# One burst of probability products per step in a streaming cross-attention kernel, with its waits redistributed and some loads issued later

## The edit

The burst after slot 5 goes: both halves of a step's weighted values stand together after slot 1 of the next step; 12 buffers of probabilities take the place of 8. The waits in TensorE's loop are handed from product to product so that none has two in front of it. The block's maxima stand in a matrix padded with zeros to 128 columns and are turned by an fp32r transpose instead of an fp32 one with 32 columns. Three loads (most of the biases, the router, the rotary factors) are issued after the keys of step t = 6 instead of ahead of the loop. Some buffers move in memory for the room.

```diff
--- before.py
+++ after.py
@@ -29,7 +29,7 @@
 CRING = 4
 GROUPS = 4
 GH = H // GROUPS
-PROBS = 8
+PROBS = 12
 EXPERTS = 8
 INNER = 512
 IC = INNER // P
...
@@ -127,11 +126,11 @@
         xnT = sb("xnT", [P, DC, P])
         stepmax = sb("stepmax", [P, BS, H])
         curmax = sb("curmax", [P, H])
-        maxparts = sb("maxparts", [P, 2, 2, PAIRS], F32R)
+        maxparts = sb("maxparts", [P, 8, 2, PAIRS], F32R)
         maxT = sb("maxT", [32, P], F32R)
 
 
-        ARENA = 183 * 1024
+        ARENA = 187 * 1024 - 128
         arena_start = (nc.sbuf_base + 31) // 32 * 32
         arena_end = arena_start + ARENA
         sb("arena", [P, ARENA // 4])
...
...
@@ -265,10 +267,6 @@
             sp.dma_start(biases[:, 0:early], dr["biases"][0:early].partition_broadcast(P)).then_inc(S["ld_q"], 16)
             for n in range(1, CRING):
                 ctx_load(n)
-            sp.dma_start(biases[:, early:], dr["biases"][early:].partition_broadcast(P)).then_inc(S["ld_small"], 16)
-            sp.dma_start(router[:, :, :], dr["router"].rearrange("(c p) n -> p c n", p=P)).then_inc(S["ld_small"], 16)
-            sp.dma_start(freqs[:, :], dr["freqs"][0:P, :]).then_inc(S["ld_small"], 16)
-
             for t in range(-2, NS + 1):
                 if CRING <= t + 6 < NS:
                     ctx_load(t + 6)
@@ -277,6 +275,10 @@
                         max_rows(b)
                 if t + 2 < NS:
                     keys_place(t + 2)
+                if t == LAG:
+                    sp.dma_start(biases[:, early:], dr["biases"][early:].partition_broadcast(P)).then_inc(S["ld_small"], 16)
+                    sp.dma_start(router[:, :, :], dr["router"].rearrange("(c p) n -> p c n", p=P)).then_inc(S["ld_small"], 16)
+                    sp.dma_start(freqs[:, :], dr["freqs"][0:P, :]).then_inc(S["ld_small"], 16)
                 if t == NS - 2:
 
                     sp.wait_ge(S["v_done"], 2 * NS)
@@ -322,6 +324,7 @@
                 pool.tensor_copy(qmat[b][:, :, :, :], qM[:, :, :, :]).then_inc(S["pool_qmat"], 1)
 
             pool.memset(qparts[:, :, :, 3, :].bitcast(F32), 0.0)
+            pool.memset(maxparts[:, :, :, :].bitcast(F32), 0.0)
             pool.memset(ones[:, :], 1.0)
             pool.memset(qM[:, :, :, :].bitcast(F32), 0.0)
             pool.memset(val[:, :, :, :, HD:VW], 1.0).then_inc(S["pool_setup"], 1)
@@ -502,8 +505,8 @@
 
                 if (t, half) == (0, 0):
                     pe.wait_ge(S["cl_ready"], n + 1)
-                    if n >= 1:
-                        pe.wait_ge(S["kl_ready"], n)
+                    if n == 1:
+                        pe.wait_ge(S["kl_ready"], 1)
                 for i in range(3 * half, 3 * half + 3):
                     pw, pc, c = products[i]
                     last = pe.matmul(k_bank[:, t * SK:(t + 1) * SK], wk[:, pw, c, t * P:(t + 1) * P], cparts[n % 2][:, pc, c, :],
@@ -513,12 +516,12 @@
 
             def values(n, j, half):
 
-                if (j, half) == (0, 0):
-                    if n >= 1:
+                if (j, half) == (0, 0) and n >= 1:
+                    turned = [b for b in range(NB) if last_step(b) == n - 3]
+                    if turned:
+                        pe.wait_ge(S["mt_read"], turned[0] + 1)
+                    else:
                         pe.wait_ge(S["val_ready"], n)
-                    done = sum(last_step(b) <= n - 3 for b in range(NB))
-                    if done:
-                        pe.wait_ge(S["mt_read"], done)
                 for i in range(3 * half, 3 * half + 3):
                     pw, pc, c = products[i]
                     last = pe.matmul(v_bank[:, j * D:(j + 1) * D], cparts[n % 2][:, pc, c, j * P:(j + 1) * P], wv[:, pw, c, :],
@@ -526,14 +529,18 @@
                 if half == 1:
                     last.then_inc(S["v_done"], 1)
 
+            def keys_placed(n):
+
+                pe.wait_ge(S[f"kt_load{n % 2}"], 96 * (n // 2) + 96)
+
             def max_scores(n, p):
 
                 m = 8 * n + p
-                if p == 0:
-                    pe.wait_ge(S[f"kt_load{n % 2}"], 96 * (n // 2) + 96)
                 if m >= 2:
                     pe.wait_ge(S["mx_read"], m - 1)
                 for a in range(2):
+                    if p == 0 and a == 1 and 0 < n + 2 < NS:
+                        pe.wait_ge(S["kl_ready"], n + 2)
                     last = pe.matmul(mx_bank[p % 2][:, a * SK:(a + 1) * SK], qM[:, p, a, :], kT[:, n % RING, p, :],
                                      start=True, stop=True)
                 last.then_inc(S["mx_done"], 1)
@@ -543,8 +550,8 @@
 
                 pe.wait_ge(S["mparts_ready"], 2 * b + 2)
                 pe.wait_ge(S["val_ready"], min(last_step(b) + 3, NS))
-                pe.transpose(v_bank[0:32, 0:P], maxparts[:, :, :, :].rearrange("q a s p -> q (a s p)").bitcast(F32),
-                             ident).then_inc(S["mt_done"], 1)
+                pe.transpose(v_bank[:, 0:P].bitcast(F32R), maxparts[:, :, :, :].rearrange("q a s p -> q (a s p)"),
+                             ident_r[:, :]).then_inc(S["mt_done"], 1)
 
             def scores(n, q):
 
@@ -555,6 +562,9 @@
                     pe.wait_ge(S["exp_ready"], k - 2)
                 for i in range(2):
                     p = 2 * g + i
+                    if q == 0 and i == 1 and n + LAG < NS:
+
+                        keys_placed(n + LAG)
                     last = pe.matmul(sc_bank[k % 3][:, i * 2 * P:(i + 1) * 2 * P], kT[:, n % RING, p, j * P:(j + 1) * P],
                                      qmat[b % 2][:, p, :, :], start=True, stop=True)
                 last.then_inc(S["sc_done"], 1)
@@ -568,7 +578,6 @@
                     pe.wait_ge(S["part_ready"], b)
                 if ch == 0:
                     pe.wait_ge(S["dve_pvzero"], 1)
-                pe.wait_ge(S["val_ready"], n + 1)
                 for g in range(GROUPS):
                     pe.wait_ge(S["exp_ready"], GROUPS * ch + g + 1)
                     for r in range(GH):
@@ -630,6 +639,8 @@
             for t in range(LAST + 2):
                 n = t - LAG
                 for q in range(8):
+                    if q == 0 and n < 0:
+                        keys_placed(t)
                     if 0 <= n < NS:
                         scores(n, q)
                     if t < NS:
@@ -644,9 +655,8 @@
                         else:
                             values(t + 2, (q - 4) // 2, q % 2)
                     if q == 1 and 0 <= n - 1:
+                        weighted_values(n - 1, 0)
                         weighted_values(n - 1, 1)
-                    if q == 5 and 0 <= n < NS:
-                        weighted_values(n, 0)
                     if t > NS and q % 4 == 3 and 2 * (t - NS - 1) + q // 4 < NB - 3:
                         turn_part(2 * (t - NS - 1) + q // 4)
             for b in range(NB - 3, NB):
@@ -885,9 +895,9 @@
                 if b >= 1:
                     dve.wait_ge(S["mt_done"], b)
                 heads = curmax[:, :].rearrange("q (p a) -> q a p", a=2)
-                dve.tensor_scalar(maxparts[:, :, 0, :], heads, -1.0, None, ALU.mult).then_inc(S["mparts_ready"], 1)
+                dve.tensor_scalar(maxparts[:, 0:2, 0, :], heads, -1.0, None, ALU.mult).then_inc(S["mparts_ready"], 1)
                 dve.wait_ge(S["mparts_ready"], 2 * b + 1)
-                dve.scalar_tensor_tensor(maxparts[:, :, 1, :], heads, -1.0, maxparts[:, :, 0, :].bitcast(F32),
+                dve.scalar_tensor_tensor(maxparts[:, 0:2, 1, :], heads, -1.0, maxparts[:, 0:2, 0, :].bitcast(F32),
                                          ALU.mult, ALU.subtract).then_inc(S["mparts_ready"], 1)
                 dve.tensor_scalar(bmax[:, b, :], curmax[:, :], 1.0, None, ALU.mult).then_inc(S["bmax_ready"], 1)
 
```

More of the change, by code:

```diff
@@ L117, in perceiver_layer @@
         kbias = sb("kbias", [P, 2])
-        vbias = sb("vbias", [P, 2, D])
         const = sb("const", [P, C_N])
@@ L160, in perceiver_layer @@
         temps_start = at[0]
+        vbias = place("vbias", [P, 2, D])
         kst = [place(f"kst{i}", [P, 2, 2 * SK], F32R) for i in range(2)]
         parts = place("parts", [P, NB, GROUPS * P])
-        parts_start = temps_start + 2 * 4096
+        parts_start = temps_start + 8 * D + 2 * 4096
         at[0] = parts_start
@@ L182, in perceiver_layer @@
         high13 = nc.alloc_sbuf_tensor_at("high13", [P, 2, 2, DC, INNER], F32R, offset=probs_start)
+        at[0] = probs_start + 2 * 2 * DC * INNER * 4
+        pT = place("pT", [P, H, P])
+        assert at[0] <= tail_start
         at[0] = temps_start
@@ L188, in perceiver_layer @@
         sm = place("sm", [P, H, P])
-        pT = place("pT", [P, H, P])
         kbd = place("kbd", [P, DC, H // DC, P])
```

## The program it belongs to

```python
def cross_attention(query_states, key_value_states):      # 128x256, 12544x256
    q = (query_states @ Wq.T + bq) -> 16 heads of 16, times 0.25
    k = key_value_states @ Wk.T + bk
    v = key_value_states @ Wv.T + bv
    attn = softmax(einsum('bhqd,bhkd->bhqk', q, k))
    return einsum('bhqk,bhkd->bqhd', attn, v) @ Wo.T + bo

x = x + cross_attention(layernorm(x), ctx_1024)
x = x + linear_attention(layernorm(x))                    # 128 rows, gated
x = x + causal_attention_and_8_experts(layernorm(x))      # 128 rows, top 2
```

## Baseline

| what | value |
|---|---|
| time, median of 3 runs (lowest to highest) | 605.74 us (604.01 to 605.99) |
| profiled execution: its own time, span | 606.0 us, 604.2 us |
| TensorE products busy | 565.0 us, 94% of the span |
| VectorE busy | 435.4 us, 72% |
| ScalarE busy | 333.1 us, 55% |
| one max reduction on VectorE (128x512 read) | 690 ns, 392 of them |
| one exponential on ScalarE (128x512) | 598 ns, 392 of them |
| busy from 100 to 200 us: TensorE, VectorE, ScalarE, DMA | 99.54 us, 76.53 us, 65.48 us, share 0.76 |
| busy from 40 to 60 us: TensorE, VectorE, ScalarE, DMA | 14.48 us, 17.91 us, 3.80 us, share 0.97 |
| granted TensorE clock, 100 to 480 us | 1.00 |

### One profiled run, no edit

The page is one execution under the profiler, slowest core; times in us unless marked ns, Lnnn a source line. Parts: engine busy times, 40 slices in busy tenths (PEclk is TensorE's granted clock), DMA queues, the critical chain, the costliest instruction groups (busy, mean ns, idle before and its releaser), DMA issues.

```text
span 604.2 us, 16152 instructions
## 1 busy us (share of the span) xinstructions
PE 565.0 (94%) x6551; PEld 510.6 (85%) x6551; DVE 435.4 (72%) x808; ACT 333.1 (55%) x629; POOL 91.6 (15%) x74
## 2 busy tenths in 40 slices
PE   4776999999999999999999999999998999976997
PEld 3775998999999899999989999899897888955886
DVE  5778877777777777777777777777776236776674
ACT  2311566667666666666666666666665750042563
POOL 6551101101111011011011110110100000006000
PEclk9789999999999999999999999999999999999899
DMA  7889677668778687797786766776657019910000
GB/s 252 129 130 148 125 115 119 115 108 127 114 112 121 111 123 114 109 124 112 110 128 110 115 118 117 120 112 97 93 89 194 4 33 377 376 52 1 1 0 9
DMA packets 44508, 70.48 MB, mean 117 GB/s; under 512 B 6772, under 2 KB 14868, under 8 KB 44308
## 3 DMA queue, kind: packets, MB, share of 16 engines
q1 hardware_dynamic: 44436, 69.47, 63.9%
HBM read 30.56 MB, written 0.13 MB: 51 GB/s over the span
## 4 chain that ended last, share of the span: by engine, by line
PE 80%; DVE 9%; DMA 5%; SPq 2%; issue 2%; ACT 1%; DVEq 0%
PE bank L558 18%; PE bank L575 16%; PE bank L537 14%; PE bank L524 10%; PE bank L509 10%; PE bank L768 4%; DMA kT<-kst 3%; PE bank L784 2%; DVE stepmax L874 2%; SPq L239 1%; PE bank L595 1%; PE bank L583 1%; DMA ctxT<-in_ctxT 1%; PE bank L494 1%; DMA qmat<-maxT 1%
## 5 line engine op out<-in xcount | busy, mean ns | idle before, releaser
L874 DVE TENSOR_REDUCE stepmax<-bank 128x2 f32<-128x512 f32 x392 | 267.6, 690 | 98.8 <-PE bank L537 69.0
L376 ACT ACTIVATE probs<-bank 128x512 f32<-128x512 f32 x392 | 231.5, 598 | 150.8 <-PE bank L558 149.4
L537 PE MATMUL bank<-kT,qM 128*128 128x256 f32 x784 | 160.6, 287 | 9.8 <-DMA kT<-kst 7.9
L558 PE MATMUL bank<-qmat,kT 128*128 128x256 f32 x784 | 165.5, 297 | 1.4 <-DMA qmat<-maxT 1.1
L558 PEld LDWEIGHTS bank<-qmat,kT 128*128 128x128 f32 x784 | 119.2, 190 | 22.6 <-issue 18.5
L537 PEld LDWEIGHTS bank<-kT,qM 128*128 128x128 f32 x784 | 122.2, 192 | 12.6 <-DMA kT<-kst 9.5
L309 POOL TENSOR_TENSOR cparts<-ctxT,cparts 128x512 fp32r<-128x512 f32 x49 | 63.0, 1285 | 352.4 <-ACT cparts L355 352.4
L524 PE MATMUL bank<-wv,cparts 128*128 128x256 f32 x588 | 103.8, 288 | 2.7 <-DVE maxT L899 2.7
L509 PE MATMUL bank<-cparts,wk 128*128 128x256 f32 x588 | 105.5, 292 | 0.6 <-POOL cparts L309 0.6
L575 PE MATMUL bank<-probs,val 128*17 128x128 f32 x3136 | 104.7, 274 | 0.0
L524 PEld LDWEIGHTS bank<-wv,cparts 128*128 128x128 f32 x588 | 85.7, 195 | 4.8 <-issue 4.7
(11 more groups left out here) (178 smaller groups left out, 305.1 us busy)
## 6 DMA issues: line engine op xcount, KB each, us to landing
kT<-kst SPq DMA_DIRECT2D x294, 128.0 KB, 4.6
ctxT<-in_ctxT SPq DMA_DIRECT2D x49, 256.0 KB, 5.3
w<-in_w SPq DMA_DIRECT2D x24, 512.0 KB, 10.0
bias<-in_biases SPq DMA_DIRECT2D x1, 1024.0 KB, 7.7
qmat<-maxT SPq DMA_DIRECT2D x26, 8.0 KB
const<-in_const SPq DMA_DIRECT2D x1, 262.0 KB, 4.2
w_xk<-in_w_xk SPq DMA_DIRECT2D x1, 256.0 KB, 3.4
w_xv<-in_w_xv SPq DMA_DIRECT2D x1, 256.0 KB, 3.8
```

Of the source, the lines that this page charges most:

```text
L376: act.activation(probs[k % PROBS][:, :, :], sc_bank[k % 3][:, :].rearrange("p (h q) -> p h q", q=P), ACT.Exp).then_inc(S["exp_ready"], 1)
L537: last = pe.matmul(mx_bank[p % 2][:, a * SK:(a + 1) * SK], qM[:, p, a, :], kT[:, n % RING, p, :], start=True, stop=True)
L558: last = pe.matmul(sc_bank[k % 3][:, i * 2 * P:(i + 1) * 2 * P], kT[:, n % RING, p, j * P:(j + 1) * P], qmat[b % 2][:, p, :, :], start=Tru ...
L874: dve.tensor_reduce(stepmax[:, n % BS, 2 * p:2 * p + 2], mx_bank[p % 2][:, :].rearrange("p (a k) -> p a k", a=2), AX_X, ALU.max).then_inc( ...
```

## On the chip

Faster: a run takes 1.0% less time than it did.

| | before | changed |
|---|---|---|
| median (lowest to highest) | 605.13 us (604.01 to 605.99), 4 runs | 598.39 us (596.67 to 599.20), 4 runs |
| ratio, 95% interval | | 0.9898 (0.9864 to 0.9931) |
| span of the profiled execution | 604.2 us | 594.9 us |

What follows compares the result with a forecast made beforehand. TensorE, busy 99.54 of 100 us, was taken to bound the steady part; burst edges -9.3, waits -1, stall +2.5, exposed last burst +1 and start -3 sum to -9.8 us, giving 596 us, range 589 to 603.

Steps and rivals of the forecast that it cites:

- one pair of burst edges less in each step: TensorE's steady part: one burst instead of two drops one entering and leaving, 0.19 us in about 49 steps, 9.3 us saved.
- The size of that cost: Entering and leaving a burst on TensorE was put at 0.09 + 0.10 = 0.19 us beside a body of 1.00 us.
- The stall given back: VectorE's 0.87 us of low key parts, no longer hidden, delays a max reduction: 0 to 0.1 us a step, 2.5 us lost.
- The loss at the end of the loop: The last burst, now whole, is exposed at the end of the loop: 1.0 us more.
- the start, 3 us for a megabyte of loads moved: At the start TensorE waits 6.8 us for placed keys, DMA share 0.97; a megabyte of biases less gives back 3 us.
- More than a step of lead for the keys: In the steady part, at DMA share 0.76 and with this lead for the keys, the moved megabyte should hide.
- The order of waits: TensorE's products behind two waits show no gap, other than perhaps 0.09 us into the burst: 0 to 4 us saved, likeliest 1.
- The fp32r transpose: The faster transpose of the block's maxima was put at under 1 us saved.
- The way to the other side: VectorE's unpaused eight slots hold TensorE 0.4 us a step, costing 20 us, ending at 612 us; slower by over 0.3%: 0.09.

## Review

### Why the prediction was right in its direction, and where its terms missed

The prediction was 596 us, faster by 9.8 us, in a range of 589 to 603. The kernel takes 598.39 us and is faster by 6.7 us, ratio 0.9898 (0.9864 to 0.9931), which makes it 6.2 us. A step below is one turn of the loop (256 context rows); "the 40 steps" are t = 6 to t = 46, in which both kernels have all their work.

- **Main cause: one pair of burst edges less in each step. Right.** TensorE sets the pace of the steady part, and with the two bursts put back and all else left as changed the kernel took 603.01 us, ratio 0.9986 to the kernel before. The single burst is thus worth 5.3 us of the 6.2, by the two intervals together some 2.7 us more or less. In the traces it gains 6.9 us over the 40 steps and loses 2.5 us behind them. The page TensorEngine Tiling (Array Packing) of the Trainium skill says under Key Properties that changing the tiling mode drains TensorE; the weighted values, 17 columns each at four column offsets, stand between full products. The traces agree in that a burst has a fixed cost of 0.32 us; a drain by itself no run here shows.
- **The size of that cost was too small.** The prediction read 0.09 us into a burst and 0.10 us behind it and took the body to grow in proportion. A burst of 64 takes 1.87 us and not 2 x 1.00, so the fixed cost is 0.32 us, not 0.19: 12.8 us over the 40 steps, where 9.3 us was predicted over 49. Less the 6.0 us of the next point, that is 6.8 of the 7.26 us by which the 40 steps became shorter.
- **The stall given back was too small by as much.** VectorE's 0.87 us of low key parts was named as what the removed burst had hidden, and put at 0 to 0.1 us a step, 2.5 us in all. It is 0.15 us, 6.0 us over the 40 steps. The wait itself was foreseen well: VectorE frees the bank at 311.68 us, just when TensorE would take it, and the max product starts at 311.73, 0.05 us late. But 0.10 us more is the slower pair behind it, as behind the wait of 1.08 us at 67.23 us (0.22 us to the next start for one product instead of 0.12). The prediction counted the wait and not the restart. With one of VectorE's two instructions for the low parts left out, the ordinary step fell from 8.92 to 8.78 us and the time to 594.03 us. The misses cancel by luck: edges, stall and end were predicted at -9.3 + 2.5 + 1.0 = -5.8 us, and the times give -5.3 though each of the three was mis-sized.
- **The loss at the end of the loop was put too small.** 1.0 us was predicted for the last burst standing whole; from t = 46 to the end of the last burst the changed kernel takes 2.64 us longer in the profile (2.51 us against the kernel with two bursts put back). Of this, 1.19 us is the half burst that used to stand ahead of the burst of t = 6; its going gave nothing there, since a wait of 1.08 us for placed keys took its place and the kernel with two bursts reached that burst as early (68.98 and 68.97 us). The rest, 1.45 us, was in part not foreseen: in the late steps, which have no keys and values to make, ScalarE is left without scores during the long burst, 1.43 us in the one looked at, and such a step takes 6.23 us instead of 6.07. With two bursts in these late steps alone that part was 1.4 us shorter in the trace, while the time was 598.06 us, which can't be told from the changed kernel's.
- **The step that failed: the start, 3 us for a megabyte of loads moved.** With the two bursts put back, all of the change that is left was worth 0.0014 of the time, 0.85 us (interval of the ratio 0.9958 to 1.0014, so at most 2.5 us), where 3 us for the loads and 1 us for the waits were predicted; that makes up most of the difference between the 9.8 us predicted and the 6.2 to 6.7 measured. The prediction read the waits for placed keys, 6.8 us in all, beside a DMA share of 0.97, which is that of 40 to 60 us. By then the loads were long done. In the kernel before the megabyte was issued at 6.04 us and took 7.7 us to land, so it was there by about 14 us, and the first wait of TensorE for placed keys began at 32.67 - 3.44 = 29.2 us:

```profile
bias<-in_biases SPq DMA_DIRECT2D x1, 1024.0 KB, 7.7
```

```profile
32.67 0.51 PE L537 MATMUL bank<-kT,qM 128*128 128x256 f32 x2 [3.44 <-DMA kT<-kst]
```

  What the move emptied was 12 to 15 us, where the DMA share fell from 0.67 to 0.07; in 20 to 40 and 40 to 60 us of the changed kernel the share is still 0.92 and 0.91 with the loads gone. The waits for placed keys were 6.8 and 1.1 us before (up to and behind 60 us), 5.8 and 2.4 us after, and 6.7 and 2.4 us with the loads alone put back in front, which took 599.34 us. How much the start gained stays open: in the traces, one of each kernel, the one with two bursts reaches the burst of t = 6 3.41 us before the kernel before does, against 0.85 us by the times of the whole.

  Part of what the traces show there is the clock. Before, TensorE's granted clock was 0.50 (the level of 1.2 GHz) from 18 to 21 us, after TensorE had been busy 0.81 of the 3 us ahead of that; in the changed kernel the clock was 1.00 there and 0.55 from 24 to 27 us, after 1.86 of 3 us busy. The page TensorE: Matmul & The Clock Gate of the Trainium skill, under What's actually happening, has an idle engine at 1.2 GHz and a busy one at 2.4. These windows agree with that in part: the falls follow waits, but not every wait brings one (before, TensorE was busy 1.01 us from 45 to 48 us, and the clock stayed at 1.00).
- **"More than a step of lead for the keys" in the steady part: true, but nearly all of it is used.** In the changed kernel the first of a step's six key DMAs is issued at 311.10 us, and the keys are wanted at 311.44 + 8.92 = 320.36 us. The sixth is issued at about 311.10 + 3.81 - 0.60 = 314.3 us and lands 4.5 us later at the median, 5.4 at most, so 0.7 to 1.5 us are left. The late loads did hide there: the waits for keys behind 60 us are 2.4 us with the loads late and with them in front. But when VectorE wrote the low key parts in two halves and the signal for the DMAs came 0.6 us later against slot 0, waits for keys appeared, steps rose up to 10.3 us and the time to 603.89 us. The page DMA: Bandwidth & Descriptors of the Trainium skill, under Anatomy of one DMA — SWDGE (gpsimd) path, which is another way of issuing than the one from SyncE here, says that DMA engines do not wait on semaphores, the issuing sequencer does; so a late signal moves all six issues, and the trace agrees.
- **The order of waits** was put at 0 to 4 us, likeliest 1. As predicted, products behind two waits showed no gap while TensorE ran freely: the ordinary step with two bursts is 9.09 us with either order. Where TensorE stops anyway the second wait does cost. At the first product of values behind the turned maxima, once in each block of four steps, the old order takes 1.06 us from the max product ahead to the scores behind and the new one 1.00, so with two bursts the last step of a block fell from 9.64 to 9.59 us, 0.33 us over the 40 steps. Under the new stall in slot 0 it costs again: with the old order put back beside the single burst, the ordinary step was 8.98 to 8.99 us instead of 8.92 and the last of a block 9.54 instead of 9.41, 3.0 us over the 40 steps. So against the kernel before the new waits save little by themselves; they keep the stall at 0.15 us where it would be 0.22.
- **The fp32r transpose** was put at under 1 us, and no gain of it can be seen. Its own record is 0.22 us instead of 0.27, but from the max product ahead of it to the scores behind it TensorE takes 0.71 us in the kernel before and 0.70 us in the changed one.
- **The way to the other side** was a stall of 0.4 us a step through VectorE. The mechanism was the right one to fear; the size was 0.15 us.

### What to carry to other kernels

Gathering small-tile products into fewer bursts saves a fixed cost for each, here 0.32 us, but a burst is also the time in which the other engines catch up: before one is removed, add up what they do between two visits of TensorE to the same bank, and count the restart (0.10 us) beside the wait. Then look at the next chain behind it, here the DMA issues that hang on VectorE's last signal with about a microsecond to spare. Before a load is moved to relieve a wait, look when it lands: here the megabyte had landed some 15 us before the first wait for placed keys began.

### What the runs showed that was not expected

- A stop of 0.05 us costs TensorE 0.15: the pair behind it takes 0.34 us to the next start instead of 0.24.
- Half a microsecond of VectorE time in the right place (one of two instructions of 0.47 us) is worth 0.14 us a step, but delaying its signal by 0.6 us costs all of the change's gain: ratio 1.0005 against 0.9898.
- Half a burst (1.19 us) taken away ahead of the burst of t = 6 gave nothing there: TensorE waited 1.08 us for placed keys in its place, and the half burst was still to be done at the end.
- With the three loads late, in all six kernels, the half-speed stretch of TensorE's start (granted clock 0.50 from 18 to 21 us) moved behind 21 us; with them in front, in both kernels, it was at 18 to 21 us. How much of the start's time hangs on it was not tried by itself.
